# Last attention: another order of side products, rough products and maxima; first experts: other waits and banks for the down products

**Profiler page.** The page is one execution under the profiler, slowest core; times in us unless marked ns, Lnnn a source line. Parts: engine busy times, 40 slices in busy tenths (PEclk is TensorE's granted clock), DMA queues, the critical chain, the costliest instruction groups (busy, mean ns, idle before and its releaser), DMA issues.

```text
span 2080.3 us, 25710 instructions
## 1 busy us (share of the span) xinstructions
PE 1734.8 (83%) x8990; PEld 1088.6 (52%) x8990; DVE 1150.4 (55%) x2206; ACT 889.5 (43%) x1397; POOL 859.7 (41%) x810
## 2 busy tenths in 40 slices
PE   6936999969966988857997887999999999966985
PEld 3436898936744222253554565555555555543652
DVE  4742544477786666741224597656666566452324
ACT  3312443413368877621222565455554455410530
POOL 2162121124497554421003364566665666734022
PEclk9767999989986999978998997899999999988997
DMA  9521323020000000061111100000000000022442
GB/s 363 179 101 56 118 85 119 15 106 1 20 1 1 3 6 4 11 265 43 39 39 56 52 1 5 27 1 1 1 1 0 1 1 1 1 94 78 140 127 83
DMA packets 62740, 116.74 MB, mean 56 GB/s; under 512 B 8239, under 2 KB 51491, under 8 KB 60056
## 3 DMA queue, kind: packets, MB, share of 16 engines
q1 hardware_dynamic: 54552, 94.92, 13.1%
q0 software_dynamic: 8064, 20.19, 2.9%
HBM read 71.22 MB, written 44.89 MB: 56 GB/s over the span
## 4 chain that ended last, share of the span: by engine, by line
PE 65%; DVE 14%; POOL 6%; ACT 6%; issue 5%; DMA 2%; another core or an unknown queue 2%; SPq 0%; POOLq 0%; ACTq 0%; DVEq 0%
PE psum L151 61%; POOL arena L1777 3%; ACT arena L1567 2%; DVE arena L2311 2%; DVE rounded L2249 1%; DVE arena L156 1%; POOL xb L1030 1%; DVE arena L2383 1%; POOL arena L1786 1%; DVE arena L172 1%; PE psum L191 1%; PE psum L667 1%; DVE arena L1155 1%; DVE rounded L898 1%
## 5 line engine op out<-in xcount | busy, mean ns | idle before, releaser
L151 PE MATMUL psum<-arena 128*128 (+19 forms) x4981 | 1154.7, 465 | 175.6 <-issue 27.9
L151 PEld LDWEIGHTS psum<-arena 128*128 128x128 f32 (+5 forms) x4981 | 564.0, 166 | 663.6 <-issue 417.9
L151 PE MATMUL psum<-rounded 128*128 128x270 f32 (+6 forms) x2688 | 485.0, 336 | 22.4 <-DVE rounded L898 19.6
L151 PEld LDWEIGHTS psum<-rounded 128*128 128x128 f32 (+3 forms) x2688 | 385.0, 190 | 107.1 <-issue 52.7
L2411 POOL TENSOR_TENSOR arena<-arena 128x1024 f32<-128x1024 f32 (+1 forms) x112 | 265.7, 2372 | 134.6 <-ACT arena L2361 130.9
L2311 DVE TENSOR_REDUCE arena<-psum 128x1 f32<-128x512 f32 x256 | 163.4, 682 | 98.8 <-PE psum L151 97.2
L2361 ACT ACTIVATE arena<-psum 128x1024 f32<-128x1024 f32 x144 | 147.5, 1025 | 153.7 <-PE psum L151 153.1
L1567 ACT ACTIVATE arena<-psum,arena 128x1024 f32<-128x1024 f32 (+1 forms) x192 | 156.5, 911 | 47.5 <-PE psum L151 47.4
L850 POOL DMA_INDIRECT arena<-yb,arena x48 | 46.0, 958 | 267.2 <-DMA yb<-arena 253.7
L1793 POOL TENSOR_TENSOR arena<-arena 128x256 f32<-128x256 f32 x128 | 95.6, 768 | 119.2 <-ACT arena L1567 118.1
L1183 POOL DMA_INDIRECT yt<-arena x40 | 39.9, 998 | 211.5 <-DVE arena L1146 209.3
(11 more groups left out here) (270 smaller groups left out, 2000.1 us busy)
## 6 DMA issues: line engine op xcount, KB each, us to landing
arena<-in_w SPq DMA_DIRECT2D x8, 2048.0 KB, 8.3
arena<-xb SPq DMA_DIRECT2D x70, 128.0 KB, 2.2
yb<-arena SPq DMA_DIRECT2D x70, 128.0 KB, 1.7
arena<-in_w1u SPq DMA_DIRECT2D x4, 2048.0 KB
xb<-arena SPq DMA_DIRECT2D x3, 2048.0 KB, 16.1
xb<-arena SPq DMA_DIRECT2D x2, 2064.0 KB, 31.9
arena<-xb SPq DMA_DIRECT2D x8, 516.0 KB
yt<-arena SPq DMA_DIRECT2D x2, 2048.0 KB, 15.7
```

Of the source, the lines that this page charges most:

```text
L151: return e.matmul(o, l, r, start=start, stop=stop, skip_group_check=True)
```

**Old kernel.**

- median of 3 runs: 2086.79 us (2085.95 to 2087.13)
- profiled execution: 2082.11 us, span 2080.3 us
- granted TensorE clock, mean: 0.909
- TensorE (PE) busy: 1734.8 us, 83% of the span
- VectorE (DVE) busy: 1150.4 us, 55%
- ScalarE (ACT) busy: 889.5 us, 43%
- GpSimd (POOL) busy: 859.7 us, 41%
- first experts: from about 175 to 407 us
- last attention's groups: from 1316.6 to 1825 us
- TensorE busy in 200 to 300 us, in 1500 to 1550 us: 92.98 us, 46.81 us
- VectorE busy in the same stretches: 46.92 us, 29.50 us

**Computes.**

```python
h = jax.nn.gelu(jnp.einsum('ecd,edh->ech', buf, W1) + b1[:, None, :], approximate=False)
y = jnp.einsum('ech,ehd->ecd', h, W2) + b2[:, None, :]
```

```python
xn = layer_norm(x, ln_media_w, ln_media_b)
zn = layer_norm(latents, ln_lat_w, ln_lat_b)
q = (zn @ Wq).reshape(b, Nz, H, Dh).transpose(0, 2, 1, 3)
kv_in = jnp.concatenate([xn, zn], axis=1)
k = (kv_in @ Wk).reshape(b, F, H, Dh).transpose(0, 2, 1, 3)
v = (kv_in @ Wv).reshape(b, F, H, Dh).transpose(0, 2, 1, 3)
sim = jnp.einsum('bhqd,bhfd->bhqf', q * scale, k)
alphas = jax.nn.softmax(sim, axis=-1)
out = jnp.einsum('bhqf,bhfd->bhqd', alphas, v)
out = out.transpose(0, 2, 1, 3).reshape(b, Nz, H * Dh)
return out @ Wout
```

**Change tried.** In the first experts the down products take bank 3 first and bank 2 second; the first block waits for the hidden tiles one by one and no longer for the next expert's rows, for which the second block waits. In the last attention the q product goes from tile 1 to tile 0 and the k or v products from tiles 2, 4, 5 to tiles 2, 5, 6; all rough products end at tile 6, ahead of the values session there, and those of tile 3 stand on both sides of its session; the maxima are taken at tile 7, and the m product goes ahead of the last values session. The reciprocals are done one quarter at tile 4 and three at tile 6.

```diff
@@ -942,7 +942,7 @@
             if x:
                 e.wait_ge(s_xpd, 3 * x)
             if x >= 2:
-                e.wait_ge(s_yd, 5 * (x - 1))
+                e.wait_ge(s_yd, 5 * (x - 1) - 1)
             for k in range(2):
                 m = e.transpose(p2[:, k, :], xg[0:28, 4, 128 * k:128 * k + 128], ident[0:28, 0:28])
             m.then_inc(s_tu, 1)
@@ -961,17 +961,24 @@
                                    XP[:, j, k, 270 * c:270 * c + 270], (k, i, j) == (0, 0, 0), (k, i, j) == (1, 1, 0))
                 m.then_inc(s_up, 1)
 
+        def down_bank(a):
+
+            return 3 - a % 2
+
         def pe_down0(e, x):
-            e.wait_ge(s_hl, 8 * x + 8)
             e.wait_ge(s_w2d, 2 * x + 2)
             for a in range(5):
                 n = 128 if a < 4 else 26
-                bk = 2 + a % 2
-                if a == 0 and x < 7:
+                bk = down_bank(a)
+                if a >= 2:
+                    e.wait_ge(s_yd, 5 * x + a - 1)
+                elif a == 1 and x < 7:
                     e.wait_ge(s_xpd, 3 * x + 6)
-                elif a >= 2 or x:
-                    e.wait_ge(s_yd, 5 * x + (0, -1, 1, 2, 3)[a])
+                elif x:
+                    e.wait_ge(s_yd, 5 * x - a)
                 for f in range(8):
+                    if a == 0:
+                        e.wait_ge(s_hl, 8 * x + f + 1)
                     for i, j in ((0, 0), (0, 1), (1, 0)):
                         m = mm(e, psum[0:n, bk, 0:256], HP[:, i, f, 128 * a:128 * a + n], W2P[:, j, f, :],
                                (f, i, j) == (0, 0, 0), (f, i, j) == (7, 1, 0))
@@ -1143,7 +1150,7 @@
                         e.wait_ge(s_f0b[x % 2], 16 * (x // 2 + 1))
                     if ny >= 3:
                         e.wait_ge(s_gth[s], 16 * (ny // 3))
-                    e.tensor_tensor(f0_Y[0:n, s, :], psum[0:n, 2 + a % 2, 0:256], f0_B2[0:n, x % 2, :],
+                    e.tensor_tensor(f0_Y[0:n, s, :], psum[0:n, down_bank(a), 0:256], f0_B2[0:n, x % 2, :],
                                     ALU.add).then_inc(s_yd, 1)
                     ny += 1
             dve_heads(e, 1)
@@ -2120,12 +2127,14 @@
             n = G // 2
             if j == 3 and G:
                 return ("s", G - 1, 0)
-            if j == 1 and G + 2 < 16:
+            if j == 0 and G + 2 < 16:
                 return ("q", G + 2, 0)
-            if j in (2, 4, 5) and n + 1 < 8:
-                return ("v" if G % 2 else "k", n + 1, (2, 4, 5).index(j))
-            if 6 <= j <= 7 and G in (8, 9, 15):
-                return ("o", G - 1 if G == 15 else G - 2, j - 6)
+            if j in (2, 5, 6) and n + 1 < 8:
+                return ("v" if G % 2 else "k", n + 1, (2, 5, 6).index(j))
+            if G in (8, 9) and j in (4, 7):
+                return ("o", G - 2, j // 7)
+            if G == 15 and j in (6, 7):
+                return ("o", 14, j - 6)
             if j == 8 and G + 1 < 16:
                 return ("m", G + 1, 0)
             return None
@@ -2268,7 +2277,11 @@
 
         def rough_step3(j):
 
-            return [0] if j == 8 else [2 * j + 1, 2 * j + 2]
+            return {0: (1, 2), 1: (3, 4), 2: (5, 6), 3: (7, 8), 4: (11, 12), 5: (13, 14), 6: (15, 16)}.get(j, ())
+
+        def rough_behind3(j):
+
+            return (9, 10) if j == 3 else ()
 
         def rough3(G, i):
 
@@ -2370,9 +2383,7 @@
 
             if G == 15:
                 return [0, 1] if j == 3 else [2, 3] if j == 4 else []
-            if G % 2:
-                return [j - 3] if 3 <= j <= 6 else []
-            return [0] if j == 5 else [1, 2] if j == 6 else [3] if j == 7 else []
+            return [0] if j == 4 else [1, 2, 3] if j == 6 else []
 
         def dve_divisors3(e, G, i):
 
@@ -2453,12 +2464,17 @@
             for G in range(16):
                 for j in range(9):
                     pe_scores3(e, G, j)
+                    if j == 8 and G + 1 < 16:
+                        pe_side3(e, side3(G, j))
+                    if j in (3, 6) and G + 1 < 16:
+                        for i in rough_step3(j):
+                            pe_rough3(e, G + 1, i)
                     for v in values_turn3(j):
                         pe_values3(e, G, v)
-                    if side3(G, j):
+                    if j < 8 and side3(G, j):
                         pe_side3(e, side3(G, j))
-                    if j < 8 and G + 1 < 16:
-                        for i in rough_step3(j):
+                    if G + 1 < 16:
+                        for i in rough_behind3(j) if j in (3, 6) else rough_step3(j):
                             pe_rough3(e, G + 1, i)
                     if j == 8 and G + 2 < 16:
                         pe_rough3(e, G + 2, 0)
@@ -2483,10 +2499,10 @@
             for G in range(16):
                 for j in range(9):
                     act_weigh3(e, G, j)
+                    if side3(G, j):
+                        act_side3(e, side3(G, j))
                     if j == 8:
                         act_values3(e, G)
-                    if side3(G, j):
-                        act_side3(e, side3(G, j))
                     for i in next_turn3(G, j):
                         act_turn(e, 7, i)
             act_turn(e, 7, 4)
@@ -2506,14 +2522,17 @@
             dve_rough3(e, 1, 0)
             for G in range(16):
                 for j in range(9):
-                    if j == 8 and G + 1 < 16:
+                    if j == 7 and G + 1 < 16:
                         dve_maxima3(e, G + 1)
+                    if j in (3, 6) and G + 1 < 16:
+                        for i in rough_step3(j):
+                            dve_rough3(e, G + 1, i)
                     if side3(G, j):
                         dve_side3(e, side3(G, j))
                     if j == 8 and G + 2 < 16:
                         dve_rough3(e, G + 2, 0)
-                    if j < 8 and G + 1 < 16:
-                        for i in rough_step3(j):
+                    if G + 1 < 16:
+                        for i in rough_behind3(j) if j in (3, 6) else rough_step3(j):
                             dve_rough3(e, G + 1, i)
                     if G:
                         for i in quarters3(G, j):
```

**Effect.** New time over old: 1.0132, so slower.

The kernel became slower: 2113.98 us (median of 4 runs, 2112.44 to 2119.73) against 2086.96 us, a ratio of 1.0132 with a 95% interval of 1.0111 to 1.0154. The profiled execution has a span of 2111.5 us.

What follows compares the result with a forecast made beforehand. TensorE was taken to bound both changed stretches, the first experts and the last attention. The terms summed as 2086.8 - 17 - 23 + 49 + 17 = 2113 us, lowered to a forecast of 2110, range 2088 to 2124.

Steps and rivals of the forecast that it cites:

- taking the next expert's rows off the way to the down products: First experts: TensorE no longer waits between experts for low parts of the next rows, seven waits and part of the eighth, -17 us.
- the removed waits: Last attention: waits of side products for low parts, 15.4 us, and of the turn for the maxima, 7.3 us, go, -23 us.
- rough products two by two behind a q or k product: Last attention: TensorE waits 1.76 us for banks VectorE reduces late, at 14 q and 14 k products, +49 us.
- three reciprocals and the maxima behind the small k product: Last attention, even groups 2 to 12: VectorE needs 5.7 us, TensorE has 2.8 us of work; 2.9 us each, +17 us.
- The step down from 2113 to 2110: Whole kernel: forecast set slightly below the sum, as some new waits may cover stalls inside the busy time.
- The strongest case for a faster kernel: Last attention: VectorE keeps up, banks and maxima are ready, both gains stand, 2047 us; chance of faster 0.14.

**Why the prediction was right, and where its terms were off.**

The forecast was slower, 2110 us within 2088 to 2124; the kernel took 2113.98 us, ratio 1.0132 (1.0111 to 1.0154).

**The main cause.** TensorE bounds the last attention, and in the new order it came to two kinds of places before VectorE had cleared the way there, because VectorE works strictly through its list: at the rough products behind a q or k product (29 waits, 41.8 us) and at the turn of the maxima (5 waits, 14.3 us). With the same list on TensorE and only VectorE's order mended (rough products reduced ahead of the low parts of q and k, the three reciprocals behind the maxima), the kernel took 2041.6 us instead of 2114.0, and the attention 489.8 us instead of 569.2 (before the change: 507.7). That is the whole loss and more.

**Experts: taking the next expert's rows off the way to the down products gives 17 us.** Right in kind, too small. The named waits fell from 19.6 us to 1.2, 18.4 us, close to what was said; the stage, cut at its first and last gelu, became 24.4 us shorter (229.0 to 204.6 us). The term left out the clock. The timeline of the kernel before has seven stops of the same length ahead of the down products, but two lengths of the 216 matmuls behind them:

```profile
192.21 27.97 PE L151 MATMUL psum<-rounded 128*128 128x256 f32 x216 [2.34 <-DVE rounded L898]
...
255.06 27.94 PE L151 MATMUL psum<-rounded 128*128 128x256 f32 x216 [2.33 <-DVE rounded L898]
286.44 26.47 PE L151 MATMUL psum<-rounded 128*128 128x256 f32 x216 [2.34 <-DVE rounded L898]
...
347.82 26.46 PE L151 MATMUL psum<-rounded 128*128 128x256 f32 x216 [2.34 <-DVE rounded L898]
```

Five of the seven took about 27.97 us, two about 26.46. At the stop that ended at 255.06 the windows show the grant:

```profile
255.00:257.00 2.00, 1.94 (x9) 1.97 (x10) 2.00 (x2) 0.34 (x1) 0.00 (x0) 0.50 0.88 318
257.00:259.00 2.00, 2.00 (x14) 2.00 (x14) 0.18 (x1) 0.00 (x0) 0.00 (x0) 0.67 0.14 45
259.00:261.00 2.00, 2.00 (x20) 2.00 (x19) 0.42 (x1) 0.00 (x0) 0.15 (x1) 1.00 0.03 8
```

Nine matmuls in 2 us at half clock, 20 at full clock a little later. So five stops cost 1.5 us each on top of their length, 7.5 us in all, and all of it went with the stops: of the 24.4 us, 16.6 were idle time (seven stops and the start of the eighth, which lies mostly behind the last gelu) and 7.8 were slow matmuls. With the experts' change alone the whole kernel took 2063.7 us, 23.2 us less than before.

**Attention: the removed waits give 23 us.** About right: in the changed kernel no product waits for low parts any more, and of the eight waits of the turn, 0.9 us each, none is left beside the longer ones told below. With both new waits mended TensorE was idle for 2.9 us of the stage instead of 24.4; the stage was 17.9 us shorter than before, as the same matmuls were recorded 3.6 us longer.

**Attention: rough products two by two behind a q or k product wait 1.76 us each for their banks, 49 us.** Right. All 28 places have the waits: one of 1.46 us (1.36 and 1.41 at two of them) for the first reduction, where the sum gives 1.4 (0.73 + 0.65), and one of about 0.37 us for the second, which is not recorded as idle. Together they are some 51 us. (The 41.8 us in 29 waits that the profile names are the first waits and one of 1.1 us elsewhere.) Reducing these products ahead of the low parts took 47.8 us off the whole kernel and 56.2 us off the stage: 42.2 us of idle time and 14.0 us of recorded busy time, as the short second waits went and the clock fell five times instead of 11.

**Attention: three reciprocals and the maxima behind the small k product cost 2.9 us in each of six even groups, 17 us.** Right in the wait, 2.86 us, but it came in five groups, 14.3 us (in group 8, where no such wait is recorded, an o product stands at tile 7; that it fills the time was not tried). And it isn't simply worth its length: moving the reciprocals behind the maxima took 23.2 us off the stage (24.6 off the kernel) where the waits for reductions were gone, and 13.5 us (9.0 off the kernel) where they stood.

**What the sum left out** is the clock, in both stages. By windows of 2.5 us, TensorE was at the lower level for some 40 us of the changed attention, 7 us of that of before; at half clock a us is worth half, so that is 16 to 17 of the 61.5 us. The other 45 are waits: 35.0 us more of idle time and some 10 us in the short second waits. The prediction's terms for these, 49 + 17 - 23 = 43 us, were right within 3 us.

**The closeness of the total is in part luck.** The experts gained 7 us more than the sum had, and the attention's stage lost 18 us more. With the two stages as they were measured the sum would give 2086.8 - 24.4 + 61.5 = 2124 us, at the very end of the range. The kernel took 10 us less: the stretch between the stages, whose code is the same, was 6 us shorter in the changed kernel's profiled execution, and the profiled execution of the kernel before was itself 5 us faster than its median. Measured by whole kernels, the attention's part cost 50.3 us (the changed kernel against the one with the experts' part alone, whose four runs spread from 2062.5 to 2071.7 us). The step down from 2113 to 2110, for stalls that the new waits might cover, went the wrong way: the new stops brought slow matmuls behind them instead.

The strongest case for a faster kernel, that VectorE keeps up and the kernel takes 2047 us, is what the kernel with VectorE's order mended shows (2041.6 us); in the changed kernel as it was it did not hold.

**What to carry to other kernels.**

When work is moved on the bounding engine, walk through the list of the engine that serves it too: what stands there ahead of the reduction, copy or maximum that the next instruction needs decides the wait, and it can be counted ahead from the durations in the timeline. Two banks let TensorE run ahead by two products only, so on VectorE the reductions that free banks go ahead of work that nobody needs for another two tiles, and reciprocals go behind the maxima. A stop of one to three us on TensorE should be priced above its length, since the clock may fall behind it. What removing one kind of stop among several wins beyond its length differed: it was nothing for the waits of 2.86 us (14.3 us of waits, 13.5 us won in the stage, the clock fell 12 times instead of 11), but the clock came back with the waits for reductions (56.2 us won in the stage, 5 falls instead of 11).

**What the runs showed of the hardware that I had not expected.**

- A stop of TensorE was often followed, though not each time, by some 3.4 us at the lower clock level, in a stage in which TensorE was busy 90% of the time. In the changed attention there are 11 such stretches: all five stops of 2.86 us have one, and six of the 28 of 1.4 to 1.5 us, each beginning within 2 us of the end of the stop. Before the change there is one, behind the longest stop of the maxima (1.30 us), and none at the 21 stops of 0.7 us; with both orders mended there is none. One stretch made a session of 12 matmuls 4.59 us long instead of 2.94, 1.65 us more.
- The stretches are not tied to one kind of stop. With the 2.86 us waits gone but the 1.5 us waits still there, there were as many (12), all behind waits of 1.5 us; with the 1.5 us waits gone there were five, one at each wait of 2.86 us.
- Equal stops need not have equal consequences: of the seven stops of 2.33 us in the experts five were followed by slow matmuls (27.97 us for 216), two were not (26.46 us). Why these two were spared is not shown.
